# Feature products of the layer-1 queries on 64 rows, two units per burst

**Trace summary.** One profiled execution on the slowest core, in us unless ns is written; L12 is line 12 of the kernel. 1 busy time (PEld: TensorE's weight loads), 2 busy tenths in 40 slices (PEclk: granted clock), 3 DMA queues, 4 the chain that ended last, 5 costly groups with the idle time before them and its releaser, 6 DMA issues. The chain is left out here.

```text
span 1534.5 us, 21395 instructions
## 1 busy us (share of the span) xinstructions
PE 1323.9 (86%) x7221; PEld 1103.4 (72%) x7221; DVE 1079.5 (70%) x1816; ACT 737.6 (48%) x1175; POOL 744.8 (49%) x654
## 2 busy tenths in 40 slices
PE   5999859999899999936999789998798899999950
PEld 4787647787677777726999679988567677777740
DVE  5678748433588888865885556676396788888847
ACT  4121124110388888822555354444234788888840
POOL 1455530001388887633664323333164576777734
PEclk9899979999899999977999899999998999999985
DMA  4000031003256666632110000002357999999938
GB/s 172 1 1 28 28 111 33 1 0 139 85 170 219 189 224 204 235 123 58 56 42 2 14 25 1 1 1 104 112 210 258 304 337 338 340 339 338 323 53 328
DMA packets 81896, 212.87 MB, mean 139 GB/s; under 512 B 20433, under 2 KB 23505, under 8 KB 79377
## 3 DMA queue, kind: packets, MB, share of 16 engines
q1 hardware_dynamic: 50160, 133.30, 24.0%
q0 software_dynamic: 31120, 77.38, 18.0%
q10 hardware_dynamic: 528, 1.05, 0.2%
HBM read 208.91 MB, written 46.79 MB: 167 GB/s over the span
## 5 line engine op out<-in xcount | busy, mean ns | idle before, releaser
L66 PE MATMUL bank<-e_w_hi,e_xt_hi 128*96 128x384 f32 (+1 forms) x444 | 168.8, 380 | 3.4 <-DVE e_w_lo L2803 3.4
L68 PE MATMUL bank<-e_w_hi,e_xt_lo 128*96 128x384 f32 (+1 forms) x444 | 161.4, 364 | 0.0
L67 PE MATMUL bank<-e_w_lo,e_xt_hi 128*96 128x384 f32 (+1 forms) x444 | 161.1, 363 | 0.0
L2692 POOL DMA_INDIRECT sums<-e_y,r_target_of x64 | 105.9, 1654 | 71.5 <-DMA sums<-e_y,r_target_of 36.7
L1240 DVE TENSOR_TENSOR e_w_lo<-e_w_raw,e_w_hi 128x2048 fp32r<-128x2048 f32 x47 | 107.8, 2293 | 32.9 <-ACT e_w_hi L1197 32.9
L1092 POOL DMA_INDIRECT e_xg<-rows,r_token_of x47 | 90.4, 1924 | 43.5 <-PE bank L68 24.4
L231 POOL TENSOR_TENSOR a_read<-a_read_n 128x256 f32<-128x256 f32 x64 | 50.3, 785 | 104.8 <-DVE a_read_n L452 104.8
L1823 POOL TENSOR_TENSOR q_g_lo<-q_gf,a_g 128x512 fp32r<-128x512 f32 x32 | 41.6, 1301 | 111.1 <-ACT a_g L1985 111.1
L66 PE MATMUL bank<-e_w_hi,e_ht_hi 128*96 128x512 f32 (+1 forms) x222 | 87.7, 395 | 2.4 <-DVE e_ht_lo L2815 1.2
L1197 ACT ACTIVATE e_w_hi<-e_w_raw 128x2048 fp32r<-128x2048 f32 x47 | 89.7, 1909 | 0.0
L67 PE MATMUL bank<-e_w_lo,e_ht_hi 128*96 128x512 f32 (+1 forms) x222 | 87.4, 394 | 0.0
(11 more groups left out here) (489 smaller groups left out, 4511.6 us busy)
## 6 DMA issues: line engine op xcount, KB each, us to landing
r_early<-in_w_gate_up SPq DMA_DIRECT2D x38, 768.0 KB, 17.0
r_early<-in_w_down SPq DMA_DIRECT2D x17, 768.0 KB, 12.4
results<-e_y SPq DMA_DIRECT2D x47, 256.0 KB, 3.6
rows<-resid SPq DMA_DIRECT2D x8, 1024.0 KB, 4.5
resid<-in_w_down SPq DMA_DIRECT2D x10, 768.0 KB, 14.1
resid<-in_w_gate_up SPq DMA_DIRECT2D x10, 768.0 KB, 18.0
e_w_raw<-in_w_gate_up SPq DMA_DIRECT2D x10, 768.0 KB, 18.8
r_w_first<-in_w_gate_up SPq DMA_DIRECT2D x6, 768.0 KB
```

What stands on the lines that cost most here:

```text
L66: pe.matmul(out, a_hi, b_hi, start=start, stop=False)
L67: pe.matmul(out, a_hi, b_lo, start=False, stop=False)
L68: return pe.matmul(out, a_lo, b_hi, start=False, stop=stop)
L2692: pool.indirect_dma_start(k.sums[p % 2], bass.IndirectOffsetOnAxis(k.target_of[:, e:e + 1], 0), y[p][:, :], None, compute_op=ALU.add).then ...
```

**Timings so far.**

| | before |
|---|---|
| runs (us) | 1548.5, 1543.93, 1537.88 |
| median (us) | 1543.93 |
| profiled execution, own time (us) | 1536.24 |
| its span (us) | 1534.5 |
| mean granted TensorE clock | 0.937 |
| TensorE busy over the span | 1323.9 us, 86% |
| VectorE, ScalarE, GpSimd busy | 70%, 48%, 49% |
| first and last start of a product of `q_hi` with `fw1_hi` | 887.0 and 1044.7 us |

**Task.**

```python
Q = heads(x @ qw + qb)                      # 16 heads of 32
Qm = elu(Q @ fw1 + fb1) @ fw2 + fb2         # fw1: 32 x 64, the same for all heads
num = einsum('bhsf,bhfd->bhsd', Qm, KV)
den = einsum('bhsf,bhf->bhs', Qm, Z)[..., None]
out = (num / maximum(den, 1e-6)) @ ow + ob
```

**Change tried.** A product of features takes only the 64 rows that are not zero. For each of the three parts the products of columns 0 (rows 0 to 63) and columns 1 (rows 64 to 127) follow each other, and write to different banks. A bank now holds the same columns of two units instead of both columns of one unit, and so the features of two units are made in one burst after every second unit of queries. Their evictions go in pairs after the burst, and the views `blocks_of` and `two_blocks` put the features where the numerators expect them. `q_hi` and `q_lo` of the next unit wait for the whole burst.

```diff
+        blocks_of = lambda g, u: g[:, u // KD % 2, :].rearrange("p (n t) -> p n t", t=CQ)[:, u % KD // 2 * 4 + u % 2:u % KD // 2 * 4 + u % 2 + 3:2, :]
+        two_blocks = lambda g, u: g[:, u % 2, :].rearrange("p (n t) -> p n t", t=CQ)
...
             for u in range(NU - 1):
                 query(u + 1)
-                features(u)
-                if u:
+                if u % 2:
+                    features(u - 1)
+                    features(u)
+                elif u:
+                    features_hi(u - 2)
                     features_hi(u - 1)
...
+            features(NU - 2)
             features(NU - 1)
             features_hi(NU - 2)
...
                 def features_lo(u):                                   # GpSimd
-                    c, m = u // KD, u % KD
-                    f = slice(2 * m * CQ, (2 * m + 2) * CQ)
                     pool.wait_ge(s_ghi, u + 1)
-                    pool.tensor_tensor(g_lo[:, c % 2, f], gf[:, u % 2, :], g_hi[:, c % 2, f].bitcast(F32), ALU.subtract).then_inc(s_glo, 1)
+                    pool.tensor_tensor(blocks_of(g_lo, u), two_blocks(gf, u), blocks_of(g_hi, u).bitcast(F32), ALU.subtract).then_inc(s_glo, 1)
...
                 def features(u):                                      # TensorE
+                    if u % 2 == 0:
+                        return
                     pe.wait_ge(s_qlo, u + 1)
                     if u >= 2:
                         pe.wait_ge(s_gev, u - 1)
-                    for a in range(2):
-                        f = slice(a * P, (a + 1) * P)
-                        mm = mm3(pe, bank[2 + u % 2][:, a * CQ:(a + 1) * CQ], fw1_hi[:, f], fw1_lo[:, f], q_hi[:, u % 2, :], q_lo[:, u % 2, :],
-                                 True, True)
-                    mm.then_inc(s_g, 1)
+                    for half in range(2):
+                        for n, (w_, q_) in enumerate(((fw1_hi, q_hi), (fw1_hi, q_lo), (fw1_lo, q_hi))):
+                            for a in range(2):
+                                r = slice(64 * a, 64 * a + 64)
+                                mm = pe.matmul(bank[2 + a][:, half * CQ:(half + 1) * CQ], w_[r, a * P:(a + 1) * P], q_[r, half, :],
+                                               start=n == 0, stop=n == 2)
+                    mm.then_inc(s_g, 2)
...
                 def query(u):                                         # ScalarE, and the same on VectorE
                     if u >= 2:
-                        act.wait_ge(s_g, u - 1)
+                        act.wait_ge(s_g, u - u % 2)
...
                 def features_hi(u):                                   # ScalarE
-                    act.activation(g_hi[:, c % 2, 2 * m * CQ:(2 * m + 2) * CQ], gf[:, u % 2, :], ACT.Copy).then_inc(s_ghi, 1)
+                    act.activation(blocks_of(g_hi, u), two_blocks(gf, u), ACT.Copy).then_inc(s_ghi, 1)
```

More of the change, by code:

```diff
@@ L1980, in features_hi @@
                 def features_hi(u):
-                    c, m = u // KD, u % KD
+                    c = u // KD
                     act.wait_ge(s_gf, u + 1)
@@ L2077, in query @@
                     if u >= 2:
-                        vec.wait_ge(s_g, u - 1)
+                        vec.wait_ge(s_g, u - u % 2)
                     m = u % KD
```

**Predicted.** TensorE was taken to bound the kernel where the change acts. Seven groups lose about 6 us, the first gains 1.4, the stage's end adds 3: likeliest plus 7 to 8 us, 1551 us, range 1537 to 1566.

**Outcome.** About level: a run takes 0.48% more time than it did.

The changed kernel takes 1548.88 us (median of 20 runs, 1536.40 to 1559.30) against 1540.58 us of the kernel before in the same rounds: 1.0048 times the time, with a 95% interval of 1.0026 to 1.0071. That is slower by 8.3 us, within 1%. The profiled execution took 1551.17 us; its span is 1549.3 us. Single executions of either kernel spread over 15 us and more, and the traced ones differ by several microseconds also outside the stage, where nothing was changed (1322 to 1337 us in the eight traces of this document). So traces are compared here by the stage alone, and kernels by the medians of their runs.

A forecast was written before the change was run, and what follows sets the result against it.

The forecast's parts named there:

- That TensorE bounds the stage: In the stretch of the stage shown, TensorE is busy for 19.25 of 20 us, so work it sheds counts unless it then waits.
- overlap decides what is shed: In the feature products, time is shed only as far as the two row halves overlap: 11.4 us if fully, otherwise nothing.
- time without overlap: For the whole kernel, if the products of the two row halves do not overlap: about 1561 us.
- What is shed: Feature products of 32 units, 22.7 us in all: full overlap sheds 11.4 us, about 1.4 us per group of four units.
- The wait of the second numerator: Before the second numerator: 0.7 us opens without features, VectorE's read comes 0.9 us late, so TensorE waits 1.6 us.
- The wait of the second project: Before the second project, let in by a split: without features to fill the time, another 0.7 us of waiting opens.
- The seven groups of the prediction: Groups with numerators: each gains 1.4 us and loses 2.3 us; the seven lose about 6 us.
- The first group: The group at the start of the stage, without numerators: gains 1.4 us.
- The end of the stage: At the stage's end, where the last two units are evicted together: 3 us added.

**Why the prediction was right in its time, and where its steps were not.**

The prediction was 1551 us, slower within 1%; measured were 1548.88 us, 1.0048 times the time before (1.0026 to 1.0071). It set out from 1543.93 us, the median of three runs, so the difference that it forecast was 7 us; measured were 8.3 us. The direction and size hold, but by luck: several terms of the sum were wrong, and the main cause was not in it.

**The main cause is TensorE's clock.** Over all runs the mean granted clock of an execution was 0.935 and 0.934 in the kernel before (29 and 23 runs) and 0.929 and 0.930 in the changed one (20 and 12 runs); single runs scatter by 0.002 to 0.003. An estimate from these: the share that is missing from 1, times the span, is about 101 us in the kernel before and 109.5 in the changed one, some 9 us more, and the time grew by 8.3.

The traces show where. In the 124 us in the middle of the query stage the granted clock fell from 0.99 to 0.94 (0.96 in a second trace), in stretches at 1.2 instead of 2.4 GHz that began during or right after the numerators, products of only 66 columns, with TensorE busy in the stretches. Groups of four units that met none took 21.7 us, as against 21.5 before; those that met one took 22.9 to 25.6. Between 884 and 1100 us TensorE ran 13.7 us at half clock before, and 37.5 and 24.4 us in two traces after (14.4, 39.6 and 26.4 if a step of 0.4 us that is only partly at half clock counts whole). At half clock the 24 products of a numerator took up to 5.1 us instead of 2.7, so about half of the time in it is lost as far as TensorE is not waiting anyway: half of the increase is 11.9 and 5.4 us, and the stage grew by 8.9 and 4.7 us.

With the numerator products widened to 128 columns, at the same spacing and for no use but the clock, both kernels ran that middle at 1.00, and the mean clock of all runs was 0.936 in both. The changed one then took 1542.80 us against 1540.65: 2.1 us apart instead of 8.3. The edit moved the changed kernel's ratio from 1.0048 (1.0026 to 1.0071) to 1.0005 (0.9977 to 1.0033), and left the kernel before at 0.9985 (0.9958 to 1.0012). All these intervals are wide beside the distances: by the times alone neither the fall from 8.3 us nor the last 2 us is certain.

Either part of the change is enough to bring the clock down. The row halves alone, in the old order, ran the middle of the stage at 0.94 and all their runs at 0.926 on average, and took 1549.12 us. The burst order alone, on all rows, ran it at 0.94 and its runs at 0.929, and took 1563.51 us, more than the clock explains. That both do it by taking other work from beside the thin numerators is a reading that fits the widened products; no run shows it by itself.

**That TensorE bounds the stage, and that overlap decides what is shed, was right.** The two row halves overlap fully, one pair every 0.12 us. The prediction's time without overlap does not follow from its own terms: seven groups that lose 2.3 us each and 3 us for the end give 1563 us, not 1561; as the products did overlap, nothing hung on it.

**What is shed was mis-sized.** The prediction took 11.4 us at full overlap, 0.7 us for each burst of two units. A burst took 0.90 us, not 0.71, and the query before it and the numerator after it 0.08 and 0.10 us more, because TensorE pays where it goes from 128 rows to 64 and back (in the same order on all rows these two took 1.43 and 2.60 us, as before the change). So a burst sheds 1.42 - 0.90 - 0.18 = 0.34 us, and 16 bursts 5.4 us. With the row halves in the old order, one unit at a time, nothing is shed: query, features and numerator took 4.75 us against 4.74. The Trainium skill says in "TensorEngine Tiling (Array Packing)", Key Properties, that changing the tiling mode drains TensorE; the trace agrees, at about 0.4 us for a burst.

**The wait of the second numerator was mis-sized.** The prediction expected TensorE to wait 1.6 us for VectorE's read of the first numerator's sums, with no features left to fill the time. That VectorE would come late, by 0.9 us, held: it began to read the first numerator's sums 3.6 us after that numerator began instead of 2.8. But the way from this read to the second numerator shrank from 2.19 us, in the group that the prediction read, to 1.0 us, so the wait is about 0.5 us. The 2.19 us held a VectorE step of 1.33 us (1.0 us in most groups) that ran beside an addition of GpSimd and ended with it; with GpSimd idle it takes 0.17 us. A wait was carried over as if it were work. The Trainium skill describes in "SBUF — State Buffer", Terms, a port pair that VectorE and GpSimd share, where the loser waits until the other's instruction is over; the trace agrees, with 1.33 us beside the addition against 0.17 without it.

**The wait of the second project was right in the groups at full clock.** The prediction expected 0.7 us of waiting for the split that lets it in; measured were 0.6 us, and 1.1 us after a slow stretch. The first project's wait, which the prediction left alone, fell from 1.1 to 0.8 us.

**So a group at full clock loses 0.2 us, not 0.9.** It sheds 0.7 us, gains waits of about 0.5 and 0.6 us and loses one of 0.3; measured from group to group the difference is 0.2 us. The seven groups of the prediction cost about 1 us instead of 6. **The first group**, without numerators, gained 2.1 us and not 1.4: from its second unit of queries to its first numerator it took 15.7 us instead of 17.8. **The end of the stage** cost 0.9 us at full clock (26.9 against 26.0 us, both with wide numerators), not 3; in the changed kernel it was 0.8 and 2.0 us. At full clock these terms come to about nothing, and the loss by the clock, which the prediction put at nothing, happened to be as large as what they had too much. The number came out right by luck.

**What to carry to other kernels.**

Before pricing a shorter product, look for what stands next to it: here, taking work out of a stretch with thin products went with a lower clock (0.935 to 0.929 over all runs), and that shows in the granted clock while the engine counts as fully busy. Compare groups at full clock with each other first, and only then add the slow stretches. Do not rest on the trace of one execution, which can be the fastest of its kernel; the mean clock over all runs settles more. And when a chain of steps is carried over into a new order, ask of each long step what ran beside it: a step that is stretched by a neighbour does not keep its length (1.33 us here, and 0.17 without it).

**What the runs showed of the hardware that was not expected.**

- The clock fell to half with no gap in TensorE's work: 4.00 us busy of each 4 us from 996 to 1008 us in the changed kernel. With numerator products of 128 columns, started 0.11 us apart as those of 66 are, it stayed at 1.00 from 920 to 1044 us in both kernels, but not at the first numerators of the stage (10.2 and 17.1 us at half clock).
- Products on two row halves in two banks overlapped fully, each with a weight load of its own: a pair started every 0.12 us, as single products of 128 rows did.
- Going from products of 128 rows to products of 64 and back cost about 0.4 us a time, as much as three overlapping pairs save.
